# Layer 3 of a four-layer network: the row gathers wait on the count of group 2 instead of group 0

**Profile.** One profiled execution on the slowest core, in us unless ns is written; L12 is line 12 of the kernel. 1 busy time (PEld: TensorE's weight loads), 2 busy tenths in 40 slices (PEclk: granted clock), 3 DMA queues, 4 the chain that ended last, 5 costly groups with the idle time before them and its releaser, 6 DMA issues.

```text
span 3291.3 us, 49871 instructions
## 1 busy us (share of the span) xinstructions
PE 3028.6 (92%) x14086; PEld 1841.4 (56%) x14087; DVE 1856.3 (56%) x4528; ACT 1337.5 (41%) x1921; POOL 313.4 (10%) x349
## 2 busy tenths in 40 slices
PE   5999999999989999999989999999996788888888
PEld 2455545554545555555546556556664566666666
DVE  5655665566547777777647677652223555444442
ACT  1543454345425555555543343322232333333333
POOL 0000000000000000000011121121112211111110
PEclk7999999999979999999999999999998899999999
DMA  6433543254131222222241111022211533333330
GB/s 205 135 104 84 161 137 105 81 161 146 46 81 49 54 55 60 60 55 60 67 175 50 33 45 49 28 75 83 86 57 64 124 77 73 74 90 91 78 87 19
DMA packets 135434, 276.61 MB, mean 84 GB/s; under 512 B 20144, under 2 KB 77873, under 8 KB 123409
## 3 DMA queue, kind: packets, MB, share of 16 engines
q1 hardware_dynamic: 122896, 241.75, 26.4%
q0 software_dynamic: 10464, 28.59, 2.9%
q10 hardware_dynamic: 2016, 5.58, 0.5%
HBM read 176.16 MB, written 99.68 MB: 84 GB/s over the span
## 4 chain that ended last, share of the span: by engine, by line
PE 75%; DVE 8%; issue 4%; DMA 4%; ACT 4%; another core or an unknown queue 2%; SPq 1%; DVEq 0%; POOL 0%; ACTq 0%; POOLq 0%
PE bank L483 7%; PE bank_u L545 6%; PE pair L529 6%; PE pair L585 5%; PE bank L506 5%; PE pair L1893 4%; PE pair L686 3%; PE bank_m L483 3%; PE pair L2718 3%; PE bank_m L2682 3%; PE pair L730 3%; PE bank L2682 3%; DVE nmax L856 2%; PE pair L494 2%
## 5 line engine op out<-in xcount | busy, mean ns | idle before, releaser
L762 ACT ACTIVATE probs<-pair 128x1024 f32<-128x1024 f32 x512 | 504.8, 1022 | 259.7 <-PE pair L529 256.3
L856 DVE TENSOR_REDUCE nmax<-bank 128x1 f32<-128x512 f32 x664 | 441.2, 685 | 217.5 <-PE bank L506 214.0
L856 DVE TENSOR_REDUCE nmax<-bank_m 128x1 f32<-128x512 f32 x360 | 246.3, 684 | 86.2 <-PE bank_m L506 80.6
L545 PE MATMUL bank_u<-probs,vext 128*32 128x512 f32 x2048 | 287.0, 634 | 0.3 <-ACT uraw L749 0.3
L2018 DVE CUSTOM_DVE_ANT_0 bank<-bank,mask_q 128x128 f32<-128x128 f32 (+1 forms) x320 | 118.4, 417 | 141.7 <-PE bank L1797 71.7
L506 PE MATMUL bank<-k_a,q_a 96*128 96x512 f32 x336 | 173.2, 550 | 22.8 <-DMA k_a<-parts_dram 19.3
L529 PE MATMUL pair<-q_a,k_a 98*128 98x512 f32 x512 | 171.5, 441 | 17.3 <-ACT probs L762 12.0
L529 PE MATMUL pair<-q,k 98*128 98x512 f32 x512 | 167.2, 410 | 3.1 <-DVEq L1528 2.2
L1928 ACT ACTIVATE probs<-pair 128x896 f32<-128x896 f32 x128 | 114.4, 919 | 126.3 <-remote 63.6
L506 PE MATMUL bank<-k,q 96*128 96x512 f32 x328 | 150.5, 493 | 15.7 <-DMA k<-parts_dram 9.5
L529 PEld LDWEIGHTS pair<-q_a,k_a 98*128 98x128 f32 x512 | 89.5, 199 | 115.8 <-ACT probs L762 69.5
(11 more groups left out here) (380 smaller groups left out, 5764.6 us busy)
## 6 DMA issues: line engine op xcount, KB each, us to landing
parts_dram<-parts SPq DMA_DIRECT2D x64, 512.0 KB, 2.8
q_a<-parts_dram SPq DMA_DIRECT2D x32, 512.0 KB, 5.1
k_a<-parts_dram SPq DMA_DIRECT2D x32, 512.0 KB, 7.0
q<-parts_dram SPq DMA_DIRECT2D x64, 256.0 KB, 3.7
xs<-xres SPq DMA_DIRECT2D x24, 512.0 KB, 3.0
xl<-xs SPq DMA_DIRECT2D x24, 512.0 KB
x_in<-xg SPq DMA_DIRECT2D x74, 128.0 KB, 2.0
yg_dram<-y_out POOLq DMA_DIRECT2D x72, 128.0 KB, 2.0
```

The costliest lines, as they stand in the source:

```text
L545: ins = nc.tensor.matmul(bank_u[32 * h:32 * h + 32, :], vext[:, kt, kv(g, h), :], probs[:, kt % 2, h * SEQ:(h + 1) * SEQ], start=(kt == 0) ...
L762: nc.scalar.activation(probs[:, kt % 2, hp * 2 * SEQ:hp * 2 * SEQ + n], st.tile(l, name)[:, 0:n], ACT.Exp).then_inc(st.free["act"].sem, 1)
L856: nc.vector.tensor_reduce(nmax[:, g % 2, qt, h:h + 1], sc.tile(l, name)[:], AX, ALU.max, negate=True).then_inc(sc.free["dve"].sem, 1)
```

**Old kernel.**

| what | value |
|---|---|
| time, median of 3 | 3289.24 us (3285.23 to 3299.3) |
| profiled execution: time, span | 3292.99 us, 3291.3 us |
| TensorE busy, share of the span | 3028.6 us, 92% |
| VectorE / ScalarE / GpSimd busy | 56% / 41% / 10% |
| mean granted TensorE clock | 0.955 |
| chain that ended last: TensorE | 75% |
| chain: "another core or an unknown queue" | 2% |

**Reference program.**

```python
def _L3_attn_ref(x, Wq, Wk, Wv, Wo):
    ...
    # blocks of 128 queries see their own block and the one before, j in (i, i + 128]
    scores = einsum('bhnqd,bhnkd->bhnqk', qb, k2) * scale
    scores = where(mask, scores, -1e30)
    p = softmax(scores)
    out = einsum('bhnqk,bhnkd->bhnqd', p, v2)
    return out @ Wo.T
...
xn = layernorm(x)
x = x + _L3_attn_ref(xn, ...) + _L3_ffn_ref(xn, ...)   # ffn: layernorm, fc1, silu, fc2, 0.5 * z + residual
```

**Change tried.** In GpSimd's program for layer 3, the last wait ahead of the gathers names group 2 instead of group 0. The two waits on the `parts_b` stores ahead of it stay.

```diff
             if FRONT[l]:
                 for i in (2, 3):
                     pool.wait_ge(*parts_stored[i].at(l, it, 16))
                     fence(pool)
-                pool.wait_ge(*stack_ready(l, it, 0))
+                pool.wait_ge(*stack_ready(l, it, 2))
                 fence(pool)
                 pool_gather_rows(pool, l, it)
```

**Outcome.** The edit hardly moved the run time (-0.48%).

| | before | after |
|---|---|---|
| time, median of 13 runs each | 3298.46 us | 3280.16 us |
| ratio after to before, 95% interval | | 0.9952 (0.9942 to 0.9962) |
| span of the profiled execution | 3291.3 us | 3281.0 us |
| TensorE busy | 3028.6 us | 3021.9 us |
| mean granted TensorE clock | 0.955 | 0.957 |

The kernel is faster by 18.3 us by the medians (0.48%, 16 us, by the ratio in the table), not by the 50 us that were forecast. The hole was not closed. It moved to another place of the round, and what it costs fell by about a quarter.

The account below looks back on a forecast made before the run. Layer 3's rounds were taken as bound by TensorE except for one hole each; closing it was worth 10.5 us a round, 74 us for seven, of which two thirds, 50 us, gave 3239 us, range 3212 to 3300.

Parts of the forecast that it names:

- The hole: Each of layer 3's seven rounds, gathers beside stacks 1 and 2: ScalarE stands 9.16 us, TensorE 6.50 us behind it.
- The direction of the move: Layer 3's rounds: the changed wait moves the gathers earlier, from 2899.20 to about 2892 us, beside stack 0 alone.
- The size of the hole and its price: Layer 3's rounds: 6.5 us idle TensorE plus 4 us at half clock, 10.5 us a round, 74 us for seven.
- The delay of the first stack: Layer 3's rounds: stack 0, now sharing the DMA engines with the gathers, should land about 2 us later.
- a backlog on the DMA engines: Layer 3's rounds: ScalarE and VectorE wait for something the same DMA engines serve, probably instructions, behind the combined backlog.
- two thirds of the hole would close: Layer 3's seven rounds: some hole may stay, so two thirds of the gain is taken, 50 us, giving 3239 us.
- it takes the gathers on top: Layer 0: stacks alone fill the DMA engines (share 1.01) while ScalarE is busy 2.82 of 3 us.
- the hole that follows the gathers: Layer 3's rounds, rival: the hole stops ScalarE beside stack 0 as well; 3317 us, slower by over 0.5% given 0.19.
- its second hole: Part of that rival: another hole stays beside the later stacks 1 and 2, some 4 us more in each of seven rounds.
- If the hole only moves, nothing changes: Layer 3's rounds: a hole merely moved leaves the time unchanged; a result within 0.5% was given 0.27.

**Why the prediction was only partly right.**

**What sets the time.** In every looped round of layer 3, results of TensorE reach ScalarE and VectorE late while GpSimd issues its eight indexed gathers, which takes 10 us. The delay begins only some microseconds into them. With the gathers left out the kernel takes 3227.65 us (ratio 0.9786 to the kernel before); with the same number of rows brought by one plain transfer on SyncE's queue, 3229.38 us (0.9783); by eight plain transfers of GpSimd, 3237.53 us on another chip (0.979). All three keep TensorE busy. The change leaves the eight gathers and only slides them along the round, so it keeps most of the cost: 0.9952, 18.3 us of about 70. Starting the gathers only when this round's third stack has landed, some 20 us later in the round, gives the same, 0.9955.

**The direction of the move: right.** The prediction said that the changed wait names a stack of the round before and so delays nothing, and that the gathers would start at about 2892 us of the round shown. The copy that opens them stands at 2891.80, 0.2 us ahead of the first stack's issue, where it stood at 2899.20 before.

**The size of the hole and its price: right.** It put the whole hole at 10.5 us a round and 74 us in all, from 6.5 us of idle TensorE and 4 us lost at 1.2 GHz. Without gathers the kernel is 70.6 us faster, and both terms hold: a round has 6.4 us less idle time of TensorE and 3.7 us less busy time than before.

**The delay of the first stack: small, and over-sized.** The prediction let the first stack of a round, now sharing the DMA engines with the gathers, land about 2 us later. Measured were 0.75 us (7.93 us from its issue to the next stack's, after 7.18 us). What this delay cost was not measured by itself.

**The step that failed.** The prediction took the hole's cause to be a backlog on the DMA engines: "I read the hole as ScalarE and VectorE waiting for something served by the same DMA engines, probably their instructions, behind the combined backlog." From this it followed that gathers beside one stack load would leave little backlog, and two thirds of the hole would close, 50 us; the kernel gained 18.3 us. Neither half holds. No packet moved on the instruction queues in 500 us with six holes. And the backlog is harmless: a plain transfer of as many rows by SyncE, with the DMA engines at a share of 1.02, left TensorE busy for 9.29 of 10 us, while gathers that ran with no stack load beside them, at a share of 0.26, still made scores of TensorE reach VectorE 2.8 us after their record ends. The prediction had compared with layer 0, whose DMA engines are as full and where ScalarE works on, and concluded "it takes the gathers on top". In the looped rounds it took the gathers and no load beside them.

**What happened in place of it.** The prediction's own rival, the hole that follows the gathers, is what the trace shows, without its second hole beside the later stacks. ScalarE stops for 4.8 to 7.0 us ahead of the first exponentials of group 2 and not for about 9 us ahead of later ones. TensorE's stop is a little shorter, 5.5 us and not 6.6 us in the mean, and in the round shown it is at 1.2 GHz for 4.30 us of work behind the hole and not for 8.13 us. A round takes 88.5 us and not 91.1 us: 1.6 us less of busy time, 1.0 us less of idle time. The sentence "If the hole only moves, nothing changes" missed these 2.6 us a round. Why the clock comes back sooner was not isolated: the gathers begin 7.4 us earlier in the round, and other work stands around it.

**Why the place matters.** Late results cost little where TensorE has other work. Where scores and exponentials go back and forth through two PSUM pairs, TensorE runs dry within a few microseconds; beside the MLP's second product it has independent work. With the gathers held back until the last weighted values, TensorE worked on, and the kernel took 3241.84 us (0.9835), although scores still reached VectorE 2.4 us and transposed heads reached ScalarE 2.8 us after their record ends. With half of the gathers at the old place TensorE idled 1.16 us in the round that was read, and the kernel took 3252.07 us (0.9844).

**What stays open.** How a gather that GpSimd issues delays TensorE's results is not shown, nor whether the indexed form of the instruction does it or the scattered rows that it reads. With the gathers behind the last weighted values TensorE's records run on at their usual pace while its results arrive up to 2.8 us late, which speaks for late signals more than for matmuls that stand; no run separates the two. Gathers alone are not enough for the delay. With them behind the last weighted values, results still came on time until 2901.62, 3.9 us after the first gather's issue. And in the first, unlooped round of layer 3 of the kernel before, which has neither exponentials nor weighted values beside them, eight gathers are issued from 2563.46 to 2573.34 and scores reach VectorE at once, as this row near their end shows:

```profile
2572.84 0.30 DVE L2018 CUSTOM_DVE_ANT_0 bank<-bank,mask_q 128x128 f32<-128x128 f32 x1 [0.28 <-PE bank L1797]
```

It is not the loop that makes the difference: with the gathers started only after this round's third stack, they ran beside that first round's exponentials, and scores recorded until 2589.68 reached ScalarE at 2592.21, 2.5 us later, where it took 0.1 us in the kernel before. What the delay needs beside the gathers was not followed further. The Trainium skill ("DMA: Bandwidth & Descriptors", section "SWDGE vs HWDGE vs iDMA") says that GpSimd's cores compute the descriptors of a software transfer and write them to rings in SBUF, a path that SyncE's transfers never touch. The harmless transfer by SyncE (3229.38 us) agrees with a cause on that path; but GpSimd's plain transfers were harmless too (0.979), so being a software transfer is not enough.

**What to carry to other kernels.**

An instruction that is off the critical path on its own engine can still hold up others: leave it out of one build before the buffers and waits around it are tuned. Put indexed gathers of GpSimd beside work of TensorE that needs no answer from another engine, here the MLP's second product, and not beside a ping-pong of scores and exponentials. And follow a wait's name down to its count: "the third group's stack" here meant the stack of a round ago, and the change moved the gathers earlier, not later.

**What the runs showed of the hardware that was not expected.**

- Eight indexed gathers of GpSimd (128 rows of 1 KB each, 0.95 us of issue each) held up results of TensorE in the looped rounds, by 2.8 us with the DMA engines only a quarter busy (share 0.26) and by up to 7 us beside stack loads; in the first round of layer 3 they held up none. Eight plain transfers of the same size from GpSimd, at a share of 1.00, did not, nor did one transfer of SyncE, at 1.02.
- The profile calls these waits "remote" or puts them down to a matmul that was recorded as done 2 to 7 us earlier. A wait on TensorE whose releaser ended long before is the sign to look for.
- A DMA share of 1.0 over 10 us left TensorE busy for 9.29 of 10 us at a granted clock of 1.00; the round took 81.2 us, against 81.1 us with the transfer left out.
